# A causal attention stage: banks of norm and proj, order of the copies out, and the way of the row maxima back to the queries

**Trace summary.** One profiled execution on the slowest core, in us unless ns is written; L12 is line 12 of the kernel. 1 busy time (PEld: TensorE's weight loads), 2 busy tenths in 40 slices (PEclk: granted clock), 3 DMA queues, 4 the chain that ended last, 5 costly groups with the idle time before them and its releaser, 6 DMA issues. The chain is left out here.

```text
span 4150.9 us, 81043 instructions
## 1 busy us (share of the span) xinstructions
PE 3360.8 (81%) x30186; PEld 2140.9 (52%) x30186; DVE 2759.8 (66%) x4317; ACT 2072.9 (50%) x4205; POOL 468.2 (11%) x543
## 2 busy tenths in 40 slices
PE   4956899837528995869999999999999998728995
PEld 2931677617318995524444444434443443318995
DVE  5655466586675555488878887778778771475555
ACT  2725233216304441207777777677767776304441
POOL 0310122123002211300000000000000000002210
PEclk8978899868759997959999999889989998859997
DMA  7424766225203322330001000100000000103323
GB/s 235 140 66 124 81 71 69 29 81 207 88 12 120 111 90 97 138 96 9 9 17 32 9 9 17 28 13 9 17 13 9 5 5 1 41 7 121 114 90 135
DMA packets 219963, 266.03 MB, mean 64 GB/s; under 512 B 18865, under 2 KB 179505, under 8 KB 219441
## 3 DMA queue, kind: packets, MB, share of 16 engines
q1 hardware_dynamic: 208944, 232.96, 21.1%
q0 software_dynamic: 10752, 29.37, 1.9%
HBM read 183.88 MB, written 78.38 MB: 63 GB/s over the span
## 5 line engine op out<-in xcount | busy, mean ns | idle before, releaser
L1778 DVE TENSOR_REDUCE attn_pmax<-attn_psS 128x2 f32<-128x1024 f32 (+3 forms) x1152 | 1289.3, 1136 | 297.6 <-PE attn_psS L1656 140.6
L1750 ACT ACTIVATE attn_prob<-attn_psE 128x512 f32<-128x512 f32 (+3 forms) x2304 | 1169.2, 559 | 442.8 <-PE attn_psE L1686 322.8
L1710 PE MATMUL attn_psO<-attn_prob,causal_values 128*17 128x256 f32 (+1 forms) x8704 | 712.1, 399 | 44.0 <-ACT attn_oT L1762 44.0
L1656 PE MATMUL attn_psS<-causal_K,causal_Q 50*128 50x512 f32 (+3 forms) x2304 | 592.3, 510 | 48.8 <-DVE attn_pmax L1778 22.7
L1686 PE MATMUL attn_psE<-causal_Q,causal_K 50*128 50x512 f32 (+3 forms) x2304 | 523.2, 443 | 40.1 <-ACT attn_prob L1750 38.8
L1656 PEld LDWEIGHTS attn_psS<-causal_K,causal_Q 50*128 50x128 f32 x2304 | 229.2, 196 | 531.6 <-issue 337.9
L1686 PEld LDWEIGHTS attn_psE<-causal_Q,causal_K 50*128 50x128 f32 x2304 | 250.1, 194 | 142.6 <-ACT attn_prob L1750 78.0
L1710 PEld LDWEIGHTS attn_psO<-attn_prob,causal_values 128*17 128x17 f32 x8704 | 150.8, 96 | 300.5 <-ACT attn_prob L1750 142.1
L1621 POOL MEMSET causal_Q<- 2x1024 f32 x64 | 60.5, 945 | 1572.1 <-PE attn_psE L1692 1526.9
L2155 DVE TENSOR_TENSOR favor_a<-favor_psA,favor_mask 128x512 f32<-128x512 f32 x128 | 82.3, 685 | 126.6 <-PE favor_psA L1997 126.6
L637 PE MATMUL top_a_x_psG<-top_a_x_aTp,top_a_x_w1p 128*128 128x320 f32 x768 | 134.7, 311 | 3.0 <-DVE top_a_x_w1p L840 3.0
(11 more groups left out here) (625 smaller groups left out, 5322.9 us busy)
## 6 DMA issues: line engine op xcount, KB each, us to landing
x_normed<-in_L_ffn_w SPq DMA_DIRECT2D x32, 1024.0 KB, 6.2
qk_pairs<-causal_split_parts SPq DMA_DIRECT2D x32, 512.0 KB, 2.7
tokens<-x_normed SPq DMA_DIRECT2D x12, 1024.0 KB, 4.5
x_normed<-expert_outs SPq DMA_DIRECT2D x12, 1024.0 KB, 10.2
qk_parts<-favor_split_parts SPq DMA_DIRECT2D x32, 384.0 KB, 2.7
favor_qs<-qk_parts SPq DMA_DIRECT2D x96, 128.0 KB
favor_ks<-qk_parts SPq DMA_DIRECT2D x96, 128.0 KB
causal_Q<-qk_pairs SPq DMA_DIRECT2D x192, 64.0 KB, 2.3
```

The source lines that it names most:

```text
L1656: mm = nc.tensor.matmul(psS[:, slot, b, 0:w], Q[n % QR][stack, p, qt * P:(qt + 1) * P], K[stack, ring, p, 0:w], start=True, stop=c < i, sk ...
L1710: mm = nc.tensor.matmul(psO[32 * h:32 * h + DH + 1, q0:q1], V[:, kt, g * G + h, :], prob[:, prob_unit(n, kt) % PR, h, q0:q1], start=(kt == ...
L1750: nc.scalar.activation(prob[:, k % PR, 2 * p + b, q0:QB], psE[:, ones_of[ev][b], q0:QB], ACT.Exp, scale=DH ** -0.5).then_inc(s.st_done, 1)
L1778: nc.vector.tensor_reduce(pmax[:, n % 2, qt * G + 2 * p:qt * G + 2 * p + 2, c], psS[:, slot_of[ev], :, 0:w], AX.X, ALU.max)\
```

**Starting point.**

| what | before |
|---|---|
| device time, median of 3 runs (lowest to highest) | 4173.71 us (4157.41 to 4179.33) |
| profiled execution: its own time, its span | 4152.63 us, 4150.9 us |
| granted TensorE clock over the span, mean | 0.874 |
| busy share of the span: PE, DVE, ACT, POOL | 81%, 66%, 50%, 11% |
| from 2000 to 3200 us: PE, DVE, ACT busy | 1130.9, 955.5, 895.4 us |
| from 1900 to 3400 us: PE busy | 1418.5 us |
| L1778, reduction of two banks (128x1024) | 1224 ns |
| L1801, reciprocal of one norm | 258 ns |

**Computes.**

```python
h = NUM_HEADS                                   # 16
Q = _split_heads(x @ WQ.T, h)
K = _split_heads(x @ WK.T, h)
V = _split_heads(x @ WV.T, h)
scores = jnp.einsum('bhqd,bhkd->bhqk', Q, K) / jnp.sqrt(jnp.float32(dk))
scores = jnp.where(causal, scores, NEG)
m = jnp.max(scores, axis=-1, keepdims=True)
e = jnp.exp(scores - m)
attn = e / jnp.sum(e, axis=-1, keepdims=True)
out = jnp.einsum('bhqk,bhkd->bhqd', attn, V)
return jnp.swapaxes(out, -3, -2).reshape(*x.shape[:-1], -1) @ WO.T
```

**Modification.**

- Norm and proj take one of the two slots of the maxima, in place of one of the three single banks. PSUM is one tile of seven banks beside psO; once the last maximum is past, scores and all others go round all seven banks.
- "out" comes 4 steps after its last score, before 5. While no maxima are left, the sums come after 3 steps and in one piece of up to 512 queries, and "out" after 3.
- The turn is one 32-bit transposition of a 128x32 tile, copied by VectorE to SBUF; one transfer takes it to DRAM and two bring it into the rows of Q. ScalarE has no part in it, and `rows` takes one VectorE operation less.
- The first score of a unit comes at least 7 steps after its turn (before 3), and the maxima are up to 77 events ahead (before 72).
- The loads of Q and K are issued in the order of the plan, each when its place comes free.

```diff
-LEAD_MAX = 72
+ONE_BANKS = (4, 5, 6)
+BANKS = 7
+LEAD_MAX = 77
+TURN_TO_SCORE = 7
...
         if p == 1:
-            if key_cols(units[n][1], kt) < QB // 2:
+            alone = at_m == len(maxima)
+            if key_cols(units[n][1], kt) < QB // 2 and not alone:
                 after(3, ("part", n, kt))
-            after(4, ("pv", n, kt))
+            after(3 if alone else 4, ("pv", n, kt))
             if kt == TB * (units[n][1] + 1) - 1:
-                after(5, ("out", n))
+                after(3 if alone else 4, ("out", n))
...
-        if at_s < len(scores) and scores[at_s][1] in turned and clock >= turned[scores[at_s][1]] + 3 \
+        if at_s < len(scores) and scores[at_s][1] in turned and clock >= turned[scores[at_s][1]] + TURN_TO_SCORE \
                 and (not ahead or at_m - at_s >= LEAD_MAX - 1):
...
+    last_max = max(at for at, ev in enumerate(plan) if ev[0] == "max")
+    for at, ev in enumerate(plan):
+        if ev[0] in ("max", "turn", "norm", "proj") and at <= last_max:
+            banks_of[ev] = [2 * (slots % MAX_SLOTS), 2 * (slots % MAX_SLOTS) + 1]
+            slots += 1
+        elif ev[0] in ("score", "turn", "norm", "back", "proj"):
+            ring = ONE_BANKS if at <= last_max else ONE_BANKS + tuple(range(2 * MAX_SLOTS))
+            banks_of[ev] = [ring[(ones + b) % len(ring)] for b in range(2 if ev[0] == "score" else 1)]
+            ones += len(banks_of[ev])
+        if ev in banks_of:
+            before[ev] = [last_user[bank] for bank in banks_of[ev]]
+            for b, bank in enumerate(banks_of[ev]):
+                last_user[bank] = (ev, b)
...
+    freed_keys = {}
+    for c, (ring, past) in key_slot.items():
+        freed_keys.setdefault(past, []).append(c)
...
-        rows = sb("rows", [P, RR, TB * G, 2], BF16)
+        mx = sb("mx", [P, 2, 2, TB])
+        rows = sb("rows", [P, 2, 2, 2, 2, TB], F32R)
+        turned_rows = sb("turned", [2 * TB * G, 2, P], F32R)
-        psS = ps("psS", [P, MAX_SLOTS, 2, QB])
-        psE = ps("psE", [P, ONES, QB])
+        psS = ps("psS", [P, BANKS, QB])
...
-                for n, (g, i) in enumerate(units):
-                    if n >= QR:
-                        sp.wait_ge(s.st_ready, last_score(n - QR))
+                def load_queries(n):
+                    g, i = units[n]
                     load(0, Q_PAIR, g, i, Q[n % QR], q_in[n % QR])
-                    for c in fresh_keys.get(n, ()):
-                        ring, past = key_slot[c]
-                        if past is not None:
-                            sp.wait_ge(s.st_ready, last_score(units.index(past)))
-                        load(1, K_PAIR, *c, K[:, ring], k_in[ring])
+
+                load_queries(0)
+                for c in freed_keys[None]:
+                    load(1, K_PAIR, *c, K[:, key_slot[c][0]], k_in[key_slot[c][0]])
+                    if 0 < c[1] < QR and c[0] == 0:
+                        load_queries(c[1])
+                for ev in plan:
+                    kind, n = ev[0:2]
+                    if kind == "score" and ev[2:] == (TB * (units[n][1] + 1) - 1, 1):
+                        sp.wait_ge(s.st_ready, last_score(n))
+                        if n + QR < len(units):
+                            load_queries(n + QR)
+                        for c in freed_keys.get(units[n], ()):
+                            load(1, K_PAIR, *c, K[:, key_slot[c][0]], k_in[key_slot[c][0]])
+                    elif kind == "turn":
+                        kept = m.max_rows[n % QR]
+                        sp.wait_ge(s.turn_out, n + 1)
+                        sp.dma_start(kept.rearrange("b a p t q -> (b a p t) q"), turned_rows[:, n % 2, :].bitcast(F32))\
+                            .then_inc(s.turn_kept, 16)
+                        sp.wait_ge(s.turn_kept, 16 * (n + 1))
+                        for b in range(2):
+                            at = slice(64 * b + MAX_ROW, 64 * b + MAX_ROW + 2)
+                            sp.dma_start(Q[n % QR][at].bitcast(F32), kept[b].rearrange("a p t q -> a p (t q)"))\
+                                .then_inc(turn_in[n % QR], 16)
...
-                    for user, b in (one for one in ones_before.get(ev, ()) if one is not None):
+                    banks = banks_of.get(ev)
+                    for user, b in (one for one in before.get(ev, ()) if one is not None):
                         if user in act_done:
                             pe.wait_ge(s.st_done, act_done[user] - 1 + b)
+                        elif user in turn_unit:
+                            pe.wait_ge(s.turn_out, turn_unit[user] + 1)
+                        elif user in max_unit:
+                            pe.wait_ge(s.s_used, max_unit[user] + 1)
                         elif user in norm_unit:
                             pe.wait_ge(s.normed, norm_unit[user] + 1)
...
                     elif kind == "turn":
                         pe.wait_ge(s.rows_ready, n + 1)
-                        for p in range(2):
-                            for b in range(2):
-                                at = 64 * b + MAX_ROW
-                                for qt in range(TB):
-                                    mm = nc.tensor.matmul(psS[at:at + 2, slot, p, qt * P:(qt + 1) * P],
-                                                          rows[:, n % RR, qt * G + 2 * p + b, :], identb[:],
-                                                          start=True, stop=True)
-                        mm.then_inc(s.st_ready, 1)
+                        nc.tensor.transpose(psS[0:2 * TB * G, banks[0], 0:P],
+                                            rows[:, n % 2].rearrange("q b a p t -> q (b a p t)").bitcast(F32),
+                                            m.ident[:]).then_inc(s.turn_ready, 1)
...
-                            pe.wait_ge(s.st_done, act_done["turn", n])
+                            pe.wait_ge(turn_in[n % QR], 32 * (n // QR + 1))
...
+                        halves = ("part", n, kt) in in_plan
                         q0, q1 = key_cols(i, kt), QB // 2 if kind == "part" else QB
-                        if kind == "part" or q0 >= QB // 2:
+                        if halves and kind == "pv":
+                            q0 = QB // 2
+                        else:
                             pe.wait_ge(s.st_done, act_done["score", n, kt, 1])
-                        else:
-                            q0 = QB // 2
-                        if kt == 0 and kind == "part":
-                            if n:
-                                pe.wait_ge(s.out_done, n)
-                            else:
-                                pe.wait_ge(s.o_zero, 1)
+                        first = kt == 0 and not (halves and kind == "pv")
+                        if first and n:
+                            pe.wait_ge(s.out_done, n)
+                        elif first:
+                            pe.wait_ge(s.o_zero, 1)
                         for h in range(G):
                             mm = nc.tensor.matmul(psO[32 * h:32 * h + DH + 1, q0:q1], V[:, kt, g * G + h, :],
                                                   prob[:, prob_unit(n, kt) % PR, h, q0:q1],
-                                                  start=(kt == 0 and kind == "part"),
+                                                  start=first,
                                                   stop=(kt == TB * (i + 1) - 1), skip_group_check=True)
                         if kind == "pv":
...
-                            mm = nc.tensor.transpose(psE[:, ones[0], t * P:(t + 1) * P], oT[:, n % 2, t * P:(t + 1) * P],
+                            mm = nc.tensor.transpose(psS[:, banks[0], t * P:(t + 1) * P], oT[:, n % 2, t * P:(t + 1) * P],
...
-                    elif kind == "turn":
-                        act.wait_ge(s.st_ready, act_ready[ev])
-                        for b in range(2):
-                            at = slice(64 * b + MAX_ROW, 64 * b + MAX_ROW + 2)
-                            last = nc.scalar.copy(Q[n % QR][at], psS[at, slot_of[ev]])
-                        last.then_inc(s.st_done, 1)
...
-                        nc.vector.tensor_reduce(mx[:], pmax[:, n % 2, :, 0:i + 1], AX.X, ALU.max)\
-                            .then_inc(s.rows_step, 1)
-                        dve.wait_ge(s.rows_step, 3 * n + 1)
-                        if n >= RR:
-                            dve.wait_ge(s.st_ready, act_ready["turn", n - RR])
-                        nc.vector.tensor_scalar(rows[:, n % RR, :, 0], mx[:], -1.0, None, ALU.mult)\
-                            .then_inc(s.rows_step, 1)
-                        dve.wait_ge(s.rows_step, 3 * n + 2)
-                        nc.vector.tensor_tensor(low[:], mx[:], rows[:, n % RR, :, 0], ALU.add)\
-                            .then_inc(s.rows_step, 1)
-                        dve.wait_ge(s.rows_step, 3 * n + 3)
-                        nc.vector.tensor_scalar(rows[:, n % RR, :, 1], low[:], -1.0, None, ALU.mult)\
```

(64 more changed lines are left out.)

7 lines of the change are left out of this document (removed).

**Outcome.**

| | before | after |
|---|---|---|
| device time, median | 4167.49 us (4157.41 to 4179.33, 4 runs) | 4058.01 us (4040.80 to 4073.17, 4 runs) |
| profiled execution: its own time, its span | 4152.63, 4150.9 us | 4058.40, 4056.7 us |
| granted TensorE clock over the span, mean | 0.874 | 0.881 |
| first maximum to first exponential | 80.8 us | 85.8 us |
| first exponential to last maximum | 1582.5 us | 1499.4 us |

The stretches are read from the first and last instructions of these kinds, and the time at the lower clock is summed from the records of the granted clock in the trace. The spans of the two profiled executions differ by 94 us.

The account below looks back on a forecast made before the run. The prediction took TensorE as the bound between 2000 and 3200 us, with only its idle time to gain. Its terms, 32 + 15 + 12 + 10 - 15 = 54 us, gave 4120 us, range 4080 to 4162 us.

Parts of the forecast that it names:

- The bound: From 2000 to 3200 us TensorE is busy 1130.9 of 1200 us; only its idle time, about 82 us from 1900 to 3400, is reachable.
- The copy of psO: At changes of unit, sums wait 37.0 us in 26 times for ScalarE's copy; taking it one step earlier frees some 32 us.
- The turn: Per unit: dropping ScalarE's two 1005 ns row copies gains 15 us; one transposition for sixteen small products gains 12 us net.
- The end, behind the last maximum: With no maxima left, scores wait for three banks; seven let some 77 scores run nearer ScalarE's pace, gaining 10 us.
- The slots: Norm and proj in maxima slots wait behind VectorE's product and reciprocal: 64 events of perhaps 0.2 us, 13 us lost.
- the strongest way to the other side: Each norm, proj and turn stops TensorE for a 1.22 us reduction: 117 us for 96 events against 69 gained, near 4222 us.
- The longer lead: Five more maxima ahead at the start cost about 2 us.

**Why the forecast of 54 us was half of what came.**

The time fell from 4167.5 to 4058.0 us, by 109 us, where the forecast had 54 us (4120 us, 4080 to 4162). The main cause is the earlier copy of psO: made alone in the kernel before, it took 53 us off. It shortens TensorE's waits and with them the time at the lower clock, and the forecast counted the waits alone.

**The bound.** The forecast said that from 1900 to 3400 us only TensorE's idle time, 82 us, was within reach. That was the step that failed. Busy time was in reach as well, since part of it ran at the lower clock. From the first exponential to the last maximum (the long stretch) the kernel before spent 200 us at 1.2 GHz and the changed one 121, and plain steps of the plan, of one maximum and one score, take 2.14 us there against 1.31 us at the full clock, so that 79 us less is worth about 31 us, an estimate. The profile before showed a granted clock of 0.94 over that stretch, and like products that took 0.79 us right behind a rest of TensorE and 0.51 us ahead of it.

**The copy of psO, forecast at 32 us: the main cause of the gain.** The wait itself was read rightly: before, TensorE waited at each of 27 changes of unit, 1.4 us in the mean and 1.7 at most, for a copy that ScalarE did behind two exponentials. These waits fell from 38.0 to 11.4 us (1900 to 3400 us), 27 us where 32 were forecast. But their price is more than their length, since the clock falls at the same places: 20 of the 21 pieces at the lower clock that began in the long stretch before did so within 2 us of the first sum behind such a copy. With the one number of this copy changed in the kernel before, and nothing else, the time fell by 53 us (0.9871, 0.9848 to 0.9894), and from first exponential to last maximum it came half from shorter idle time and half from shorter busy time of the same 15046 instructions of TensorE. With that number put back in the changed kernel the time rose by 91 us, and the time at the lower clock from 121 to 254 us. The mis-sized term is this one, by 21 us in the old kernel and by 59 us beside the longer lead. Why the clock falls at one change of unit and not at another is open. At one of them the 7 us behind a wait of 1.74 us read 0.52 in the kernel before and 0.76 with the late copy put back in the changed kernel, and behind the changed kernel's 0.47 us they read 0.76 too.

**The turn, forecast at 15 + 12 us: one transposition and transfers in place of sixteen small products and ScalarE's two copies.** Right in kind and too small. With ScalarE's copies and the sixteen products put back the kernel took 4110.6 us, 52 us more by the medians, 35 us by the profiled executions. In the profiled execution the time at the lower clock hardly changed (127 against 121 us in the long stretch), and half of the 31 us more in that stretch was busy time, half idle; TensorE waited 22.5 us for the slots that ScalarE's copies held, where the forecast read 7.7 us from a kernel with a lead of 72. The 12 us do not come out of the forecast's own rows either: 18.5 us busy and 6.9 us of waits, less 28 transpositions of 0.35 us, are 15.6 us. A transposition took 0.29 us. The transfers were hidden, as forecast: none of the computing engines waited for one from 1900 to 3500 us.

**The end, behind the last maximum, forecast at 10 us.** Last maximum to last exponential went from 114.5 to 87.1 us, and putting back the three banks and the sums of the old end cost 33 us. The pace before was taken from a quiet place of 1.27 us a score; the mean of the whole end was 1.62 us, with its 28 us at the lower clock, and with seven banks and the earlier sums it is 1.15 us and no time at the lower clock. A mean over the stretch should have been taken.

**The slots, forecast at a loss of 13 us, and the strongest way to the other side.** The forecast had norm and proj delay TensorE in the slots of the maxima, and at worst for a whole reduction each time. Neither was seen. With norm and proj back in the three single banks the kernel took 4068.8 us, with an interval that overlaps that of the changed kernel, and the long stretch was 1498.0 against 1499.4 us. TensorE's waits for slots that VectorE holds did grow, from 6.7 to 21.5 us from 1900 to 3400 us, but they are 22.4 us with norm and proj back, so these two are not the reason. None is over 0.8 us, so no event stopped TensorE for a whole reduction of 1.22 us.

**The longer lead, forecast at 2 us.** At the start it cost 5 us (80.8 to 85.8 us). In the kernel before, though, the lead of 77 maxima and the seven steps from turn to score, without the rest of the change, cost 59 us (1.0157, 1.0110 to 1.0203): the waits for ScalarE's copy of psO and for its copies into Q grew from 38.0 and 7.7 to 44.1 and 17.6 us, and the time at the lower clock from 228 to 301 us in the long stretch and the end. The parts put back singly, 91, 52, 33 and 11 us, add up to 187 us and not to 109. That fits with it, as each was put back beside the longer lead, but no run shows that it is the reason. How much the lead costs with the copy already early was not tried.

By the Trainium skill, "TensorE: Matmul & The Clock Gate", section "HAM oscillation — how this bites in real kernels", a TensorE that waits for transfers between groups of matmuls starts the next group at the lower clock and pays for it each time; those waits were longer than any here. The traces agree in kind, with waits of 1.7 us at most, and not in each case. With the copy alone made earlier in the kernel before, 13 pieces at the lower clock began in the long stretch in place of 21. With it put back in the changed kernel there were 24 in place of 12.

**What to carry to other kernels.**

Where TensorE is busy for 94% and its clock is not at its full level throughout, the waits in the profile can be about half of what their removal brings, as here: compare the time of one and the same product before and behind a wait, and count the stretches at the lower clock with it. Where an engine takes its work in the order of a plan, a short copy for which another engine waits is worth putting ahead of the exponentials that can wait; one step of the plan brought 53 us here. A change of several parts should be costed in the order of work that it makes, since the longer lead and distance, which looked free, cost 59 us beside the old copies.

**What was not expected of the hardware.**

TensorE was busy for 94% of the time before, and none of its waits from 1900 to 3400 us was over 1.75 us. Even so it spent 200 of 1582 us at half the clock, in pieces of which most, 13 of 21, were 6.8 us long and nearly all lay at the changes of unit. A copy of only two partitions with 1024 numbers each took ScalarE 1005 ns, more than the exponentials of 128 partitions with 512 numbers (595 ns) or the copy of psO, also 128 partitions with 512 numbers (592 ns): here the length of a row counted, and not the number of rows.
